# Two tuned schedules of one macaron block: serial stages with layer 1 run in every cycle, against interleaved blocks with layer 1 run once and folded output weights

### What does this kernel compute?

```python
x = x + 0.5 * ffn(layernorm(x))      # first half
x = x + attn(layernorm(x))           # attention
x = x + 0.5 * ffn(layernorm(x))      # second half; x is [8, 4096, 1024]

def ffn(x):
    gf = global_net(x.mean(axis=1))                  # 1024-512-256-1, gelu, gelu, sigmoid
    out = x
    for _ in range(3):                               # cycles
        h = gelu(out @ w1 + b1)                      # layer 1: 1024 -> 1024
        h = gelu(h @ w2 + b2)                        # layer 2: 1024 -> 512
        h = gelu(h @ w3 + b3)                        # layer 3: 512 -> 256
        tf = sigmoid(h @ w4 + b4)                    # layer 4: 256 -> 1
        coupling = 0.1 + adaptive_range * (0.7 * gf + 0.3 * tf - 0.5) * 2
        o_r, o_i, p_r, p_i = split(out, 4)
        out = out + coupling * concat([p_r, -p_i, -o_r, o_i])   # twist
    return out

def attn(x):                                         # chunks of 128 tokens
    q, k, v = x @ w_q.T, x @ w_k.T, x @ w_v.T
    sq, sk = elu(q) + 1, elu(k) + 1
    mem = (sq @ memory) / clip(sq @ memory_norm)
    A = sq @ sk.T * causal_mask                      # plus a running state S and z
    local = (A @ v + sq @ S) / clip(A.sum(-1) + sq @ z)
    g = sigmoid(gate)
    return (g * mem + (1 - g) * local) @ w_o.T
```

### What does the change do?

All 2335 lines of the program are replaced. What the new one does:

- Layer 1 once per block. With the twisted state linear in the couplings, layer 1 of every cycle is a combination of two products of the normalized input, u and v. They are made of three products of half depth (24 groups of 4 matmuls a block). VectorE forms the pre-activation of cycles 2 and 3 from u and v in bf16 (`coupled`, `turn`); no layer 1 matmul runs in them.
- The u and v groups of later blocks are placed between layers 2, 3 and 4 of the present block (`cycle`, `FILL`).
- The value and memory weights are multiplied by w_o once, on the chip (`fold_group`, 256 matmuls in the first half); the product by w_o for each block is gone. Weights stay in SBUF.
- x stays with tokens on the partitions, in f32; its normalized bf16 form is written to DRAM and read back transposed by DMA (`load_xt`, 28 loads; 7 more for k in `transpose_sk`). Only the first four blocks are transposed by TensorE. Statistics are VectorE's bn_stats.
- The coupling of a token is computed on all partitions (the weights of layer 4 are repeated), so that no one-partition rows are left; the final update of x is four ScalarE pieces of 256 columns and one VectorE instruction a tile of 128 tokens.
- The first pass already runs u and v and the first cycle of the first two blocks. The last block of all runs in two halves of 256 tokens.
- One block of instructions for each engine, with one semaphore for each signal, in place of many small blocks and engine drains.

Matmuls of 512 columns, or the equal of it, in the program: 128x128 by 128x512 products in each half of the new kernel, 8 x (96 + 3 x 42) = 1776; folding 256; attention 8 x (128 q and k + 64 values + 64 memory + 84 local + 20 scores + 64 state) less 64 of the first and 64 of the last block = 3264; 7072 in all. Besides these it has about 1000 small ones (transposes, token sums, denominators).

```diff
-...
-                    def emit_cycle(b, cyc):
-                        for et in range(DT):
-...
-                                pHs[psl].wait(te)
-                                for dt in range(DT):
-                                    i = te.matmul(
-                                        out=pH[:, psl, :],
-                                        lhsT=cw1_sb[:, dt, et * 128:(et + 1) * 128],
-                                        rhs=xnp[:, b % 2, dt, :],
-                                        start=(dt == 0), stop=(dt == DT - 1))
-                                i.then_inc(s_te.h, 1)
-                            s_te.v += 1
-                            mm_done = s_te.v
-...
+FILL = [(1, 2, 6), (1, 2, 6), (3, 3, 0)]
+AHEAD = {"A": [2, 3, 4, None, 5, 6, 7, None], "C": [1, 2, 3, 4, 5, 6, 7, None]}
+...
+        def transposes(ph, b):
+            for bk2 in range(4):
+                bk = take(("T", ph, b, bk2))
+                dst = ps[:, bk, :].bitcast(BF16)
+                for half_ in range(2):
+                    dt = 2 * bk2 + half_
+                    for tt in range(NTT):
+                        if bk2 == 0 and half_ == 0:
+                            te.wait_ge(*xn_ok.at((ph, b, tt)))
+                        i = te.transpose(out=dst[:, half_ * T + tt * 128:half_ * T + tt * 128 + 128],
+                                         in_=xtok_tile(ph, b, tt)[:, dt * 128:(dt + 1) * 128],
+                                         identity=idb[:, :])
+                i.then_inc(bank_full[bk], 1)
+...
+        def uv_group(ph, b, g):
+            et, which = g // 3, g % 3
+...
+            bk = take(("UV", ph, b, g))
+            for n in range(4):
+                if which == 0:
+                    lhs, rhs = w1[:, et // 4, K_TILES[n], wcols], sums_of(ph, b)[:, n, :]
+                elif which == 1:
+                    lhs, rhs = w1[:, et // 4, U_TILES[n], wcols], xt[:, slot, U_TILES[n], :]
+                else:
+                    lhs, rhs = ffn[ph]["w1n"][:, n, cols], xt[:, slot, V_TILES[n], :]
+                i = te.matmul(out=ps[:, bk, :], lhsT=lhs, rhs=rhs, start=(n == 0), stop=(n == 3))
+            i.then_inc(bank_full[bk], 1)
+...
+        def layer2(ph, b, k):
+            bks = [take(("L2", ph, b, k, et)) for et in range(4)]
+            if ph == "A" and b == 0 and k == 0:
+                te.wait_ge(*w2_ld.at("w2"))
+            steps = [(kt, et) for kt in range(L2_ALL) for et in range(4)]
+            steps += [(kt, et) for et in range(4) for kt in range(L2_ALL, DT)]
+            for kt, et in steps:
+                if kt % 2 == 0 and et == 0:
+                    te.wait_ge(*h1_ok.at((ph, b, k, kt // 2)))
+                i = te.matmul(out=ps[:, bks[et], :], lhsT=w2[:, kt, et * 128:(et + 1) * 128],
+                              rhs=ffn[ph]["h1"][:, kt, :], start=(kt == 0), stop=(kt == DT - 1))
+                if kt == DT - 1:
+                    i.then_inc(bank_full[bks[et]], 1)
+...
+        def fold_group(which, g):
+            src = wv_st if which == "v" else mem_st
+            if g == 0:
+                te.wait_ge(*(wv_ld if which == "v" else mem_ld).at("ld"))
+            dt, eh = g // 2, g % 2
+            bk = take(("F", which, g))
+            for ct in range(DT):
+                i = te.matmul(out=ps[:, bk, :], lhsT=src[:, ct, dt * 128:(dt + 1) * 128],
+                              rhs=wo_st[:, ct, eh * T:(eh + 1) * T],
+                              start=(ct == 0), stop=(ct == DT - 1))
+            i.then_inc(bank_full[bk], 1)
+...
+        def state_group(b, g):
+            dt, eh = g // 2, g % 2
+            if g == 0:
+                te.wait_ge(*skt_ld.at(b))
+            bk = take(("S", b, g))
+            for jt in range(NTT):
+                i = te.matmul(out=ps[:, bk, :], lhsT=skt[:, jt, dt * 128:(dt + 1) * 128],
+                              rhs=v_sb[:, jt, eh * T:(eh + 1) * T],
+                              start=(jt == 0), stop=(jt == NTT - 1))
+            i.then_inc(bank_full[bk], 1)
+...
+        def cycle(ph, b, k):
+            layer2(ph, b, k)
+            filler(ph, b, k, 0)
+            layer3(ph, b, k)
+            filler(ph, b, k, 1)
+            layer4(ph, b, k)
+            filler(ph, b, k, 2)
+...
+        transposes("P", 0)
+        token_sums("P", 0)
+        for i in P_STEPS:
+            if i in P_L2:
+                layer2("A", P_L2[i], 0)
+            if i in P_L3:
+                layer3("A", P_L3[i], 0)
+            if i in P_L4:
+                layer4("A", P_L4[i], 0)
+            if i in P_UV:
+                for g in range(3):
+                    uv_group("A", P_UV[i][0], 3 * P_UV[i][1] + g)
+            if i in P_T:
+                transposes("P", P_T[i])
+                token_sums("P", P_T[i])
+            if i in P_SUMS:
+                token_sums("P", P_SUMS[i])
+        token_sums("P", NB - 1)
+        uv_group("A", 2, P_LAST)
+        uv_group("A", 2, P_LAST + 1)
+        gnet("A", 1)
+        uv_group("A", 2, P_LAST + 2)
+        gnet("A", 2)
+        uv_group("A", 2, P_LAST + 3)
+        gnet("A", 3)
+        filler("A", 0, 0, 2)
+        for b in range(NB):
+            for k in range(3):
+                if b > 1 or k > 0:
+                    cycle("A", b, k)
+        for b in range(NB):
+            for which in QK_ORDER[b]:
+                for et in range(DT):
+                    qk_group(b, which, et)
+                if 0 < b < NB - 1 and which == "k" or b == NB - 1 and which == "q":
+                    for g in range(8):
+                        value_group(b, g)
+                if b > 0 and which == "k":
+                    token_sums("B", b - 1)
+            if 0 < b < NB - 1:
+                for g in range(16):
+                    state_group(b, g)
+            if b == 0:
+                memory_out(b, 0, 0)
+                memory_out(b, 0, 1)
+                memory_out(b, 1, 0)
+            scores(b)
+            if b > 0:
+                memory_out(b, 0, 0)
+                memory_out(b, 0, 1)
+            denominators(b)
+            for tt in range(NTT):
+                for eh in range(2):
+                    if tt > 0 and (b, tt, eh) != (0, 1, 0):
+                        memory_out(b, tt, eh)
+                    local_out(b, tt, eh)
+            if b == 0:
+                for g in range(16):
+                    state_group(b, g)
+        for g in range(NG):
+            uv_group("C", 0, g)
+            if g == 11:
+                token_sums("B", NB - 1)
+            if g in (13, 16, 19):
+                gnet("C", (13, 16, 19).index(g) + 1)
+        for b in range(LAST):
+            for k in range(3):
+                cycle("C", b, k)
+        last_cycles()
+...
+    def vector_program(v):
+...
+        def coupled(ph, b, k):
+            u, vv = uv_buffers(ph, b)
+            p1 = ffn[ph]["p1"]
+            c = ffn[ph]["cbf"][:, :].unsqueeze(1).broadcast_to([128, 2, T])
+            v.wait_ge(*freed_at(("L4", ph, b, k - 1)))
+            if (ph, b, k) == ("A", 1, 1):
+                v.wait_ge(*h1_ok.at(("A", 0, 2, 3)))
+            step(v.tensor_scalar(out=ffn[ph]["cbf"][:, :], in0=tanh_row(ph, b, k - 1),
+                                 scalar1=kap, scalar2=c0[ph], op0=ALU.mult, op1=ALU.add))
+            term = p1 if k == 1 else u
+            if k == 1:
+                v.wait_ge(*freed_at(("UV", ph, b, NG - 1)))
+            for op, p in COUPLED:
+                if op == "mult":
+                    i = v.tensor_tensor(out=pair(term, p), in0=pair(vv, p), in1=c, op=ALU.mult)
+                    i.then_inc(*mul_ok.up((ph, b, k, p)))
+                else:
+                    v.wait_ge(*mul_ok.at((ph, b, k, p)))
+                    i = v.tensor_tensor(out=pair(p1, p), in0=pair(p1, p), in1=pair(u, p), op=ALU.add)
+                    i.then_inc(*pre_ok.up((ph, b, k, p)))
+                if (op, p) == ("add", 0):
+                    for kind, which, g in fillers(ph, b, k - 1, 2)[:2]:
+                        if kind == "UV":
+                            uv_group(ph, which, g)
+...
+        def turn(ph, b):
+            u, vv = uv_buffers(ph, b)
+            c = ffn[ph]["cbf"][:, :].unsqueeze(1).broadcast_to([128, 2, T])
+            for p in range(5):
+                if p < 4:
+                    i = v.tensor_tensor(out=pair(u, p), in0=pair(u, p), in1=c, op=ALU.mult)
+                    i.then_inc(*turn_ok.up((ph, b, p)))
+                if p > 0:
+                    v.wait_ge(*turn_ok.at((ph, b, p - 1)))
+                    i = v.tensor_tensor(out=pair(vv, p - 1), in0=pair(vv, p - 1),
+                                        in1=pair(u, p - 1), op=ALU.subtract)
+            step(i)
+...
+    def sync_program(q):
+...
+        def load_xt(ph, b):
+            src = {"A": xn1_d, "B": xn2_d, "C": xn3_d}[ph]
+            n = xt_item(ph, b) - 2
+            if n < NB:
+                q.wait_ge(*freed_at(("UV", "A", n, NG - 1)))
+            elif n < 2 * NB:
```

(250 more changed lines are left out.)

3395 lines of the change are left out of this document (1373 added, 2022 removed).

### What does the profiler show before the change?

How to read it: one execution, slowest core, us unless ns; L and a number is a source line. 1 busy time by engine, 2 the same in 40 slices (tenths; PEclk the granted TensorE clock), 3 DMA queues, 4 the chain that set the end, 5 groups by cost and what they waited for, 6 DMA issues and landing times. The chain is left out here.

```text
span 5067.0 us, 34731 instructions; the slowest of 8 cores (5013.4 to 5067.0 us)
## 1 busy us (share of the span) xinstructions
PE 2691.8 (53%) x10855; PEld 1123.3 (22%) x10855; DVE 1705.1 (34%) x2399; ACT 1257.0 (25%) x1457; POOL 222.6 (4%) x203
## 2 busy tenths in 40 slices
PE   1120565564746457757755766742236556457465
PEld 1010122221212123213322322310012222223222
DVE  3332333343252323322322332325433422432433
ACT  1211233323323232023122123111123223133131
POOL 0000000000000011011111111000000000000000
PEclk8555778787878788988988888875568778678687
DMA  4554101001000221321331231232120010000000
GB/s 127 156 178 134 61 1 67 0 17 50 1 33 1 87 44 40 90 60 38 79 83 34 75 83 42 50 100 69 59 93 0 17 50 0 31 36 1 34 1 34
DMA packets 358787, 272.81 MB, mean 54 GB/s; under 512 B 271541, under 2 KB 273617, under 8 KB 358610
## 3 DMA queue, kind: packets, MB, share of 16 engines
q1 hardware_dynamic: 347090, 239.13, 16.1%
q10 hardware_dynamic: 11520, 31.46, 2.0%
HBM read 192.96 MB, written 77.59 MB: 53 GB/s over the span
## 5 line engine op out<-in xcount | busy, mean ns | idle before, releaser
L206 PE MATMUL p1pH<-p1xnp,p1cw 128*128 128x512 bf16 x1536 | 401.0, 429 | 159.7 <-ACT p1xnp L97 87.2
L206 PE MATMUL p4pH<-p4xnp,p4cw 128*128 128x512 bf16 x1536 | 398.6, 427 | 153.4 <-ACT p4xnp L97 84.9
L206 PEld LDWEIGHTS p1pH<-p1xnp,p1cw 128*128 128x128 bf16 x1536 | 163.0, 108 | 402.4 <-issue 266.1
L206 PEld LDWEIGHTS p4pH<-p4xnp,p4cw 128*128 128x128 bf16 x1536 | 162.6, 108 | 394.3 <-issue 256.7
L206 PE MATMUL ptr<-idf,x0t 128*128 128x128 f32 x256 | 58.6, 402 | 339.8 <-DVE stg L97 179.8
L97 DVE TENSOR_SCALAR p4crow<-row,c 1x512 bf16<-1x512 f32 x24 | 12.8, 533 | 637.0 <-ACT row L97 637.0
L206 PE MATMUL pA_<-xn_p,wq_strip 128*128 128x512 bf16 x512 | 137.6, 421 | 168.5 <-DVE xn_p L97 108.3
L97 DVE TENSOR_SCALAR p1crow<-row,c 1x512 bf16<-1x512 f32 x24 | 12.8, 533 | 618.1 <-ACT row L97 618.1
L97 ACT ACTIVATE row<-row 1x512 f32<-1x512 f32 x80 | 50.2, 628 | 662.1 <-DVE row L97 659.8
L206 PE MATMUL p1pG<-p1h,p1cw 128*128 128x512 bf16 (+1 forms) x816 | 183.8, 379 | 57.6 <-ACT p1h L97 57.6
L206 PE MATMUL p4pG<-p4h,p4cw 128*128 128x512 bf16 (+1 forms) x816 | 183.8, 379 | 56.9 <-ACT p4h L97 56.9
(11 more groups left out here) (218 smaller groups left out, 4399.0 us busy)
## 6 DMA issues: line engine op xcount, KB each, us to landing
x_sb<-x2f SPq DMA_DIRECT2D x12, 2048.0 KB, 9.6
x0t<-hs SPq DMA_DIRECT2D x8, 2048.0 KB, 17.2
x0f<-stg SPq DMA_DIRECT2D x8, 2048.0 KB, 9.8
x_sb<-x1f SPq DMA_DIRECT2D x8, 2048.0 KB, 9.1
wq_strip<-awq SPq DMA_DIRECT2D x64, 256.0 KB, 3.2
wk_strip<-awk SPq DMA_DIRECT2D x64, 256.0 KB, 3.0
wq_strip<-awm SPq DMA_DIRECT2D x64, 256.0 KB, 3.2
wo_strip<-awo SPq DMA_DIRECT2D x64, 256.0 KB, 3.5
```

The source lines that it names most:

```text
L206: i = getattr(e, name)(*a, **kw)
```

### What were the times without the change?

| | |
|---|---|
| time, median of 3 runs | 5064.57 us (5057.43 to 5124.95) |
| profiled execution, its own span | 5067.0 us (slowest of 8 cores; 5013.4 to 5067.0) |
| TensorE matmuls | 2691.8 us busy, 53%, 10855 instructions |
| VectorE | 1705.1 us, 34% |
| ScalarE | 1257.0 us, 25% |
| GpSimd | 222.6 us, 4% |
| DMA | 272.81 MB, mean 54 GB/s |
| granted TensorE clock, mean of a core | 0.770 to 0.776 |

### What did the forecast say?

The prediction took TensorE to bound the new kernel and summed 1563 us of large matmuls, 94 of small ones, 50 of first-pass idling, 30 of bubbles and 15 for the end to 1752 us; it forecast 1750 us, range 1650 to 1930.

### What happened to the run time?

The edit saved 67.0% of the run time.

The new kernel took 1672.56 us (median of 4 runs, 1671.17 to 1676.23) against 5094.76 us of the kernel before (median of 4, 5057.43 to 5352.96); the ratio is 0.3299, with a 95% interval of 0.3283 to 0.3315. It is 3.0 times as fast. Some executions of the kernel before, like the one of 5352.96 us, fall into a slower state, and the ratio, like every time from here on, leaves them out.

A forecast was written before the change was run, and what follows sets the result against it.

The forecast's parts named there:

- The step that carried it: Whole kernel: most of TensorE's waiting, 47% of the old span, goes; TensorE then bounds it and its work is summed.
- the chain of layers, coupling, twist and cast: Halves of the kernel before: this dependent sequence was said to leave TensorE 56 us of work in 100.
- 7072 matmuls of 512 columns: Whole new kernel: large matmuls at 221 ns each, from 32 of layer 2 in 7.07 us; 1563 us.
- about 1000 small ones: Whole new kernel: small matmuls at the 94 ns of a 128-column one (24.1 us for 256); 94 us.
- waits in the first pass: First pass: loads and stores take about 140 us against some 90 us of matmuls, so TensorE idles 50 us.
- bubbles in the two halves: Halves: ScalarE's some 43 us a block against 49 us of matmuls leaves bubbles of a few per cent; 30 us.
- end of the last block: End of the kernel: finishing the last block costs about 15 us.
- lower clock, drains before holes: Whole span: a clock below 1.00 would add time, but 221 ns with its drain takes it back; nothing added.
- The rival: 35 transposing reads through DRAM: at 150 us each they alone would make 5250 us, so slower; chance 1 in 100.

### Why was the prediction right, and where its sum was off?

The step that carried it was right: the prediction let the change take away TensorE's waits (47% of the old span), took TensorE as the bound of the new kernel, and added up its matmuls. The main cause of the factor of 3 is that TensorE's idle time fell from 2375 to 83 us, 67% of what was saved. The rest, 1105 us, is matmuls taken away and matmuls run at a higher clock (0.99 instead of 0.77).

What the runs show of it:

- The new kernel is bound by TensorE. With 1920 matmuls of a layer 1 put back in, and nothing else, it took 2066.7 us instead of 1672.6, 205 ns each where their spacing (from one start to the next) is 216 ns.
- The order has a price of its own. With the same instructions, but the groups that work ahead for a later block put in one lump for 11 of the 16 blocks, it took 1871.1 us, 198 us more: 113 us of waits, and 87 us of busy time, mostly slower matmuls. After a hole of 4.4 us a layer 2 took 9.2 us at a granted clock of 0.76 instead of 7.1 us at 1.00.
- Filling the holes is only about half of what took the waits out of the cycles. In the kernel before, TensorE idles 10 us of the 37.4 us that a cycle takes; in the new one with the lump, where nothing lies between the layers, a cycle takes 16.7 us and TensorE idles 5 us of it. The new cycle has no layer 1, no twist in f32 and no cast; which of these is worth how much no run shows.
- In the old order the saved work would have been worth half. Cutting 1792 layer 1 matmuls from it gave 200 us, 112 ns each, against 205 ns each in the new one, since waits for the other engines grew in their place and the clock fell to 0.72. Cutting half of VectorE's twist gave another 199 us, and both together 382 us. So inside the old cycles the two engines stand on one chain, and lightening one part gives back a share.
- The prediction named the chain of layers, coupling, twist and cast as what leaves TensorE idle in the halves. That is about half of it: of the 1096 us of idle time in the halves, waits inside the cycles are at most 554 us, and most of the rest lies between pairs of blocks, 322 us of it ending with ScalarE's squares of x for the norm. In the new kernel VectorE and GpSimd make the statistics beside the matmuls, and no such wait is left in its halves.
- The gain of the input pass (545 us before, part of 132 us after), of the attention (1676 us before, 697 us after), of the second global network (281 us before, in the stream of the second half after) and of the statistics is read from the two traces. The first three hold 1279 of the 2375 us of idle time. None of it was taken apart by runs.

The sum came out 82 us too high (1752 us against a span of 1669.6). "Small ones" are matmuls of 128 columns or fewer. A drain is the time that a matmul's record goes on after the next could have started, 0.16 us here. Term by term:

| term | predicted us | measured us |
|---|---|---|
| 7072 matmuls of 512 columns | 1563 (221 ns) | 1526 (215.8 ns: a run of 64 starts 13.81 us before the next run) |
| about 1000 small ones | 94 (94 ns) | 31 (token sums 25 ns, transposes 56 ns, denominators about 1.1 us a block) |
| waits in the first pass | 50 | 31 |
| bubbles in the two halves | 30 | 17, and 11 in the attention, which had no term |
| end of the last block | 15 | 24 of idle time |
| lower clock, drains before holes | 0 | 30 (what is left of 1669.6) |

The term that was mis-sized most is that of the small matmuls. The prediction took 94 ns from a group of 128-column transposes of the old kernel, which run in short bursts: each burst has a drain in it, and some run at a lower clock (16 of them took 1.89 us in one place and 1.06 us in another). It used this for about 1000 matmuls, most of which stream one or two columns. This one term is 63 us of the 82. A token sum in the new kernel, 32 matmuls of one column, is over in 0.80 us, and 64 matmuls of 512 columns ahead of it in 13.82 us:

```profile
621.14 13.98 PE L569 MATMUL ps<-wvo,xt 128*128 128x512 bf16 x64
634.96 0.94 PE L591 MATMUL ps<-onesz,xtok 128*128 128x1 bf16 x32
635.76 4.48 PE L580 MATMUL ps<-xt,wq_sb 128*128 128x512 bf16 x20
```

The Trainium skill, page "TensorE: Matmul & The Clock Gate", under "Wait — 56ns, not 53.3ns?", gives a floor of about 25 ns from start to start for small matmuls and 215.7 ns for 512 columns at full clock; the trace agrees with both.

The second miss is the spacing: 221 ns came from a burst of 32 with its drain. The prediction noted that and set it against a loss of clock. Both are there, 37 us one way and part of 30 us the other, and that they nearly cancel is luck. The rival, that transposed loads would take 150 us each, did not happen: they take 5 us.

### What carries over to other kernels?

Before costing a restructured kernel, ask whether its matmuls can run without waiting for the chain. If so, their number times their spacing is most of the time: 7072 x 215.8 ns is 1526 of 1669.6 us here, at a granted clock of 0.99, and all other terms together are 9%. Look for the largest wait before explaining the idle time by the chain one has in mind; here the cycles held only about half of the halves' idle time, and the norm between them much of the rest. Work cut from a serial order returns only a share of its length, here about half for layer 1 and 72 to 79% for the twist. Independent matmuls fill a chain's holes only where banks come free in time: nine groups in the largest hole gave back 53 of 198 us. For small matmuls take the spacing from a long run of them, not the busy time of larger ones that run in short bursts.

### What was not expected of the hardware?

- Eight cores at 95% busy TensorE, on random inputs, kept a granted clock of 0.987 to 0.989, and 64 matmuls of 512 columns took 13.98 us on the slowest core. The Trainium skill, page "TensorE: Matmul & The Clock Gate", under "Seeing it yourself", says that three cores of a die with dense matmuls bring it to 1.95 GHz, 13/16. By that the 7072 matmuls alone would have taken about 1878 us (an estimate, 1526 x 16/13). The trace does not agree: no run of the new kernel shows such a clock, and the measurement decides.
- The clock fell after short holes. One of 4.4 us, behind a layer 2 that had run at 1.00, left the next 9.2 us at a mean of 0.76; one of 3.0 us left the next 8.6 us at 0.82. In the old kernel at 53% busy the mean was 0.77, and cutting matmuls from it lowered it to 0.72 to 0.73.
- A 1 MB block read back transposed by DMA ran in 5.2 us (median of 20, from 3.8 to 11.9), in a program that all eight cores run.
